# Expert layers: sorted rows without padding, a masked second pass for blocks over a boundary, all gathers ahead of the scatters

## The chip, the cores and the metric

The kernel runs on one core of a Trainium2 chip, in one launch. The metric is the device time of that launch in microseconds. A core has TensorE (PE, matmuls; PEld its weight loads), VectorE (DVE), ScalarE (ACT), GpSimd (POOL) and SyncE (SP), each with its own instruction stream; they meet by semaphores. Here POOL issues the indirect transfers and SP the direct ones.

## The reference, cut to what matters

2048 tokens of 128 features pass through eight layers. The change touches the four expert layers: the second half of the layer `_L0_ffn_ref`, used twice (top 2 of 8 experts, hidden size 256), and `_L1_ffn_ref`, used twice (top 1 of 8, hidden size 512). Everything is float32.

```python
# top 2: t = rmsnorm(x, g2)
vals, idx = top_k(softmax(t @ router_w), 2)
w = vals / sum(vals)
y_e = (silu(t @ w1[e]) * (t @ w3[e])) @ w2[e]        # for the two chosen e
x = x + sum_k w[k] * y_e[k]
# top 1: xn = layernorm(xt) * ln_g + ln_b
e = argmax(softmax(xt @ Wr + br)); gate = max(softmax(...))
y = (relu(xn @ W1[e] + b1[e]) @ W2[e] + b2[e]) * gate
```

## The kernel before, in words

The kernel is a sequence of stages, each a scope of its own with a program per engine and a barrier at its end: `load_and_normalize`, linear attention, latent attention and `experts_top2` (e21), attention, latent attention and `experts_top2` again (e22), state space, `experts_top1` (e11), window attention, `experts_top1` (e12), store. Waits are written by hand: an engine stands in its own order at each `wait_ge`, and what is behind it in that stream waits as well.

An expert stage has three parts. First the routing: PE turns the tokens and forms the logits, VectorE finds the best experts and, in `locate`, the place of each token in a list sorted by expert, padded per expert to whole blocks of 128 (`NB` blocks: 39 for top 2, 23 for top 1, the most that padding can need). PE inverts that list with one-hot products (`find`), and VectorE makes of it the index of each block's rows (`indices`, L418 to L425). `experts` gives each block's expert as an offset into the weights. Meanwhile ACT writes the normalized tokens to `tn` or `xn`, and SP stores them to `rows_x` in memory.

Then the blocks. POOL gathers the 128 rows of a block from `rows_x` by an indirect transfer into one of six slots `xg` and scatters finished blocks from one of four slots `yb` to `rows_y`; `Exchange.run` (L467) issues six gathers, and then a scatter and a gather in turn. Padding reads and writes spare rows behind the tokens. For a block PE reads the expert's offset into a register (`value_load`), turns the block (`norm_turn`, L1420), forms the hidden values (`up`, L1430: one product of 512 columns with the expert's slice of `w13`), turns them (`hidden_turn`, L1438) and forms the output (`down`, L1447, two products). ACT scales the turned block (L1482), takes silu (L1492) and copies the output to `yb` (L1498); VectorE multiplies by the gate half (L1532) and copies the turned hidden values (L1538). In top 1, ACT copies the expert's slice of W1 (L2564), the up (L2508) is four products with that copy as weights, so that hidden values come out turned, and down (L2521) is four products and a bias product (L2523). A matmul in float32 is two passes of the array.

Last, SP loads `rows_y` back in token order once all scatters have landed, VectorE forms the weighted sum, and POOL and ACT do the closing normalization.

In `load_and_normalize`, SP also clears the spare rows of `rows_x` with one transfer (L509) and waits for it before the stage ends.

Of the kernel before, what the change touches and what calls it, by code (L numbers as in the profile page):

```python
# [24 lines left out]
P = 128  # L25
# [204 lines left out]
def most_blocks(choices):  # L230

    return (choices * NT * P + E * (P - 1)) // P
# [46 lines left out]
class Places:  # L279

    def __init__(self, scope, choices):
        sb, sem, K = scope.sbuf, scope.raised, choices
        self.K, self.NB = K, most_blocks(K)
        NBK, KT = self.NB, K * NT
        self.one_hot = [sb(f"p_one_hot{k}", [P, NT, E]) for k in range(K)]
        self.chosen = sb("p_chosen", [P, E, NT], BF16)  # L290
        self.cum, self.n, self.more = sb("p_cum", [P, E * NT + 1]), sb("p_n", [P, E]), sb("p_more", [P, E, NT])
        self.blocks, self.ends, self.delta = sb("p_blocks", [P, E]), sb("p_ends", [P, E + 1]), sb("p_delta", [P, E])
        self.base, self.place = sb("p_base", [P, E, NT]), sb("p_place", [P, E, NT])
# [8 lines left out]
        self.gone, self.expert, self.at = sb("p_gone", [P, NBK, E]), sb("p_expert", [P, NBK]), sb("p_at", [P, NBK], I32)  # L302
        self.token = sb("p_token", [P, NBK])
        self.chosen_ready, self.counted = sem("chosen_ready"), sem("counted")
        self.low_ready, self.high_ready, self.tiles_ready = sem("low_ready"), sem("high_ready"), sem("tiles_ready")
        self.rows_ready, self.hot_ready = sem("rows_ready"), sem("hot_ready")
        self.found, self.index_ready, self.at_ready = sem("found"), sem("index_ready"), sem("at_ready")
# [44 lines left out]
    def locate(self, nc, dve, steps, m, ps):  # L352

        K, NBK, KT = self.K, self.NB, self.K * NT
        starts, ends, cum = self.cum[:, 0:E * NT:NT], self.cum[:, NT:E * NT + 1:NT], self.cum[:, 0:E * NT]
# [4 lines left out]
        dve.wait_ge(*steps.done(nc.vector.tensor_tensor(self.n[:], ends, starts, ALU.subtract)))  # L360
        dve.wait_ge(*steps.done(nc.vector.tensor_tensor(self.more[:], self.n[:].unsqueeze(2).to_broadcast([P, E, NT]),
                                                        m.multiples[:, 0:NT].unsqueeze(1).to_broadcast([P, E, NT]),
                                                        ALU.is_gt)))
        dve.wait_ge(*steps.done(nc.vector.tensor_reduce(self.blocks[:], self.more[:], AX.X, ALU.add)))
        dve.wait_ge(*steps.done(nc.vector.tensor_tensor_scan(self.ends[:, 1:], m.ones_wide[:, 0:E], self.blocks[:], 0.0,
                                                             ALU.mult, ALU.add)))
        dve.wait_ge(*steps.done(nc.vector.scalar_tensor_tensor(self.delta[:], self.ends[:, 0:E], float(P), starts, ALU.mult,
                                                               ALU.subtract)))
        dve.wait_ge(*steps.done(nc.vector.tensor_tensor(self.base[:], cum.rearrange("p (e t) -> p e t", e=E),
                                                        self.delta[:].unsqueeze(2).to_broadcast([P, E, NT]), ALU.add)))  # L370
        dve.wait_ge(*steps.done(nc.vector.tensor_tensor(self.place[:], ps[:, 0:E * NT].rearrange("p (e t) -> p e t", e=E),
                                                        self.base[:], ALU.add)))
# [31 lines left out]
    def experts(self, nc, dve, steps, m, unit):  # L404

        NBK = self.NB
        dve.wait_ge(*steps.done(nc.vector.tensor_tensor(
            self.gone[:], self.ends[:, 1:].unsqueeze(1).to_broadcast([P, NBK, E]),
            m.counting[:, 0:NBK].unsqueeze(2).to_broadcast([P, NBK, E]), ALU.is_le)))
        dve.wait_ge(*steps.done(nc.vector.tensor_reduce(self.expert[:], self.gone[:], AX.X, ALU.add)))  # L410
        nc.vector.tensor_scalar(self.at[:], self.expert[:], E - 1.0, float(unit), ALU.min, ALU.mult)\
          .then_inc(self.at_ready.sem, 1)
# [13 lines left out]


ROWS_X = NT * P + most_blocks(2) * P


class Exchange:

    def __init__(self, nc, scope, m, places):
        self.nc, self.m, self.places, sem = nc, m, places, scope.raised
        self.xg = [scope.sbuf(f"xg{n}", [P, D]) for n in range(SLOTS)]
        self.yb = [scope.sbuf(f"yb{n}", [P, D]) for n in range(STORES)]  # L440
# [4 lines left out]
        self.taken, self.y_ready = sem("xg_taken"), sem("yb_ready")  # L445
        self.x_stored = sem("x_stored", 16)
# [8 lines left out]
    def gather(self, pool, b):  # L455
        at = bass.IndirectOffsetOnAxis(self.places.index[:, 0, b:b + 1], 0)
        if b >= SLOTS:
            pool.wait_ge(*self.taken(b - SLOTS))
        self.nc.gpsimd.indirect_dma_start(self.xg[b % SLOTS][:], None, self.m.rows_x, at)\  # L459
            .then_inc(self.m.fetched[b % SLOTS], 16)  # L460

    def scatter(self, pool, b):
        at = bass.IndirectOffsetOnAxis(self.places.index[:, self.places.K - 1, b:b + 1], 0)
        pool.wait_ge(*self.y_ready(b))
        self.nc.gpsimd.indirect_dma_start(self.m.rows_y[0:self.places.K * ROWS_X, :], at, self.yb[b % STORES][:], None)\  # L465
            .then_inc(self.m.stored[b % STORES], 16)

    def run(self, pool):
        n = self.places.NB
# [13 lines left out]
    def store_x(self, sp, x, ready):  # L483

        tokens = self.m.rows_x[0:NT * P, :].rearrange("(t p) d -> p t d", p=P)
        for g in range(NGROUP):
            own = slice(g * GROUP, (g + 1) * GROUP)
            sp.wait_ge(*ready(g))
            sp.dma_start(tokens[:, own, :], x[:, own, :]).then_inc(self.x_stored.sem, 16)


def load_and_normalize(nc, m):

    with Scope(nc, "first") as scope:
# [5 lines left out]
        rows_cleared = scope.raised("rows_cleared", 16)  # L500
# [829 lines left out]
def experts_top2(nc, m, name):  # L1330
# [5 lines left out]
    C = F0 // P  # L1336
    with Scope(nc, name) as scope:
        sb, sem = scope.sbuf, scope.raised
        steps = Chain(scope, "steps")
        places = Places(scope, 2)  # L1340
        exchange = Exchange(nc, scope, m, places)
        fin = Layers(scope, steps)
        NBK = places.NB
        ms, var, r = sb("ms", [P, NT]), sb("var", [P, NT]), sb("r", [P, NT])
        tn = sb("tn", [P, NT, D])
# [6 lines left out]
        tT = [sb(f"tT{n}", [D, P]) for n in range(2)]  # L1352
        silu, hid, hT = ([sb(f"{w}{n}", [P, F0]) for n in range(2)] for w in ("silu", "hid", "hT"))
        both, y = sb("both", [P, NT, D]), sb("y", [P, 2, NT, D])
        bank = [scope.psum(f"bank{n}") for n in range(8)]
        ps_x, ps_h, ps_hT, ps_y = bank[0:2], bank[2:4], bank[4:6], bank[6:8]
# [5 lines left out]
        tT_ready, up_done, silu_ready, hid_ready = sem("tT_ready"), sem("up_done"), sem("silu_ready"), sem("hid_ready")  # L1362
        hT_done, hT_ready, y_done, both_ready = sem("hT_done"), sem("hT_ready"), sem("y_done"), sem("both_ready")
# [16 lines left out]
        def _(pool):  # L1380
            places.clear(nc)
# [9 lines left out]
        def _(pe):  # L1391
# [24 lines left out]
            def norm_turn(b):  # L1416
# [3 lines left out]
                nc.tensor.transpose(ps_x[b % 2][:, 0:P], exchange.xg[b % SLOTS][:], m.ident).then_inc(exchange.taken.sem, 1)  # L1420

            expert = {}

            def up(b):
                expert[b] = pe.value_load(places.at[0:1, b:b + 1], min_val=0, max_val=(E - 1) * F0)
                pe.wait_ge(*tT_ready(b))
                if b >= 2:
                    pe.wait_ge(*hid_ready(b - 2))
                w13 = m.e2_W13[:].rearrange("d e f -> d (e f)")
                nc.tensor.matmul(ps_h[b % 2][:], tT[b % 2][:], w13[:, bass.ds(expert[b] * 2, 2 * F0)], start=True, stop=True)\  # L1430
                  .then_inc(up_done.sem, 1)

            def hidden_turn(b):
                pe.wait_ge(*hid_ready(b))
                if b >= 2:
                    pe.wait_ge(*hT_ready(b - 2))
                for c in range(C):
                    last = nc.tensor.transpose(ps_hT[b % 2][:, c * P:(c + 1) * P], hid[b % 2][:, c * P:(c + 1) * P], m.ident)  # L1438
                last.then_inc(hT_done.sem, 1)

            def down(b):
                pe.wait_ge(*hT_ready(b))
                if b >= 2:
                    pe.wait_ge(*exchange.y_ready(b - 2))
                w2 = m.e2_W2[:].rearrange("f e c d -> f (e c d)")
                for c in range(C):
                    last = nc.tensor.matmul(ps_y[b % 2][:, 0:D], hT[b % 2][:, c * P:(c + 1) * P],  # L1447
                                            w2[:, bass.ds(expert[b] + c * D, D)], start=c == 0, stop=c == C - 1)
# [1670 lines left out]
```

## Time and profile before

| | us |
|---|---|
| three runs, median (lowest to highest) | 1788.86 (1785.36 to 1795.40) |
| the profiled execution | 1785.33, its span 1783.5 |
| busy PE, VectorE, ScalarE, POOL | 1283.3, 994.2, 817.8, 510.4 |
| all 124 gathers (mean) / all 124 scatters (mean) | 121.6 (0.981) / 122.1 (0.985) |
| ACT in top 2, mean of one: norm copy L1482, silu L1492, output copy L1498 | 0.372, 0.385, 0.265 |
| VectorE in top 2, mean of one: product L1532, copy L1538, weighted sum of 128 columns L1550 | 0.421, 0.418, 0.346 |
| ACT in top 1, mean of one: weight copy L2564 | 0.619 |

Times of the trace are microseconds from the start of the span. Busy is the time in which an engine had an instruction running; reads of a register, waits and address steps of the instruction streams are not counted in it. A timeline row gives start, duration, engine, line of the kernel, operation, what is written and read, and in brackets the idle time of that engine before it and what ended it.

### The profile page before, as it was taken

The numbers are of one execution on the slowest core, as the hardware profiler recorded it, in microseconds if no ns is written. First come the engines' busy times: TensorE is split into PE (matmuls) and PEld (weight loads), VectorE is DVE, ScalarE is ACT, GpSimd is POOL, SyncE is SP. The second block draws the span as 40 slices with busy tenths as digits, with TensorE's granted clock in tenths as the row PEclk, the third lists the DMA queues.
The fourth block names the chain that finished last, engine by engine and source line by source line (L and its number), as shares of the span: only waits on it lengthen the run. The fifth ranks groups of instructions, "written<-read, shape, count | busy, mean of one in ns | idle before, by whom it ended". The sixth has DMA issues, their size and how long they took to land. (4 is left out here: it accounts for less than half of the span.)

```text
span 1783.5 us, 32350 instructions
## 1 busy us (share of the span) xinstructions
PE 1283.3 (72%) x10064; PEld 834.2 (47%) x10064; DVE 994.2 (56%) x3542; ACT 817.8 (46%) x2139; POOL 510.4 (29%) x793
## 2 busy tenths in 40 slices
PE   3999768888477299999995888857715665944394
PEld 2666434445244166666662444434413444922283
DVE  2666556775532476776774766653235855248522
ACT  2455335554232376666661555523225523734264
POOL 1111121111376101111113111127731323724474
PEclk9999959997698699999996899959967866967587
DMA  5000030000111410000000000011120001100012
GB/s 192 12 12 12 21 119 7 6 6 0 43 52 42 139 35 3 3 3 6 3 1 9 8 6 6 3 33 48 48 59 1 2 1 37 52 28 0 24 49 68
DMA packets 54653, 53.59 MB, mean 30 GB/s; under 512 B 7833, under 2 KB 46241, under 8 KB 54561
## 3 DMA queue, kind: packets, MB, share of 16 engines
q1 hardware_dynamic: 46624, 36.18, 6.6%
q0 software_dynamic: 7936, 16.27, 3.1%
q8 instruction: 47, 0.77, 0.2%
q14 instruction: 46, 0.37, 0.1%
HBM read 30.34 MB, written 15.93 MB: 26 GB/s over the span
## 5 line engine op out<-in xcount | busy, mean ns | idle before, releaser
L459 POOL DMA_INDIRECT e_xg<-rows_x,e_p_index x124 | 121.6, 981 | 115.9 <-DVE e_p_index L425 79.4
L1133 ACT ACTIVATE lt_wts<-lt_psum_keys 128x768 f32<-128x768 f32 x128 | 104.2, 814 | 93.7 <-PE lt_psum_keys L972 93.7
L465 POOL DMA_INDIRECT rows_y<-e_yb,e_p_index x124 | 122.1, 985 | 73.6 <-issue 30.2
L1430 PE MATMUL e_psum_bank<-e_W,e_tT 128*128 x156 | 93.1, 680 | 43.6 <-ACT e_tT L1482 41.0
L1532 DVE TENSOR_TENSOR e_hid<-e_silu,e_psum_bank 128x256 f32<-128x256 f32 x78 | 32.9, 421 | 152.2 <-ACT e_silu L1492 152.2
L1248 DVE TENSOR_REDUCE lt_mx<-lt_psum_rows 128x2 f32<-128x256 f32 x136 | 57.3, 421 | 106.2 <-PE lt_psum_rows L972 106.0
L1857 ACT ACTIVATE at_wts<-at_masked,at_nmax 128x128 f32<-128x128 f32 (+1 forms) x256 | 112.7, 449 | 0.4 <-DVE at_nmax L1937 0.4
L1945 DVE COPY at_wtsT<-at_psum_turned 128x384 f32<-128x384 f32 x128 | 65.4, 552 | 69.1 <-PE at_psum_turned L1699 69.1
L1848 ACT ACTIVATE at_sizes<-at_psum_bank 128x384 f32<-128x384 f32 x128 | 55.8, 488 | 91.6 <-PE at_psum_bank L1664 91.2
L1249 DVE TENSOR_REDUCE lt_mx<-lt_psum_rows 128x2 f32<-128x512 f32 x136 | 92.5, 680 | 0.0
L1498 ACT COPY e_yb<-e_psum_bank 128x128 f32<-128x128 f32 x78 | 20.7, 265 | 141.1 <-PE e_psum_bank L1447 141.1
L1937 DVE CUSTOM_DVE_ANT_0 at_masked<-at_sizes,consts 128x128 f32<-128x128 f32 (+1 forms) x256 | 78.7, 363 | 0.0
L2634 DVE TENSOR_SCALAR e_hT<-e_psum_bank,e_b 128x128 f32<-128x128 f32 x92 | 28.0, 346 | 88.1 <-PE e_psum_bank L2508 88.1
L1602 POOL TENSOR_TENSOR at_idle<-eps,minus_one 128x1 f32<-128x1 f32 x32 | 6.1, 190 | 246.1 <-DVE at_rtotal L1951 246.1
L1011 PE MATMUL lt_psum_pv<-lt_wts,lt_vz 128*32 128x256 f32 (+1 forms) x1024 | 60.6, 358 | 11.3 <-DVE tokens L1277 11.3
L891 POOL TENSOR_TENSOR lt_split<-lt_rest,lt_split 128x256 bf16<-128x256 f32 x20 | 13.3, 667 | 175.3 <-DVE lt_split L1233 175.3
L1699 PE MATMUL at_psum_turned<-consts,at_wts 128*128 128x128 f32 x384 | 54.7, 279 | 11.6 <-DVE at_v L1928 6.5
L731 ACT ACTIVATE la_expo<-la_psum_bank 128x512 f32<-128x512 f32 x64 | 39.8, 622 | 49.3 <-PE la_psum_bank L655 24.9
L972 PE MATMUL lt_psum_rows<-mask_q,ident_bf 128*128 128x256 bf16 x272 | 57.2, 295 | 0.0
L1699 PEld LDWEIGHTS at_psum_turned<-consts,at_wts 128*128 128x128 f32 x384 | 40.8, 140 | 34.6 <-issue 20.0
L1716 PE MATMUL at_psum_o<-at_wtsT,at_v 128*64 128x256 f32 (+1 forms) x512 | 55.8, 339 | 0.7 <-DVE at_oT L1956 0.5
L965 PE MATMUL lt_psum_rows<-lt_kT,lt_qT 24*128 24x128 bf16 x272 | 32.1, 232 | 30.1 <-DVE lt_mx L1249 19.9
(443 smaller groups left out, 3603.6 us busy)
## 6 DMA issues: line engine op xcount, KB each, us to landing
e_y<-rows_y SPq DMA_DIRECT2D x24, 256.0 KB, 4.1
lt_xin<-tokens SPq DMA_DIRECT2D x20, 128.0 KB, 2.0
rows_x<-tokens SPq DMA_DIRECT2D x1, 2496.0 KB, 14.3
e_W<-in_L_ffn_w SPq DMA_DIRECT2D x2, 1024.0 KB, 7.2
rows_x<-e_tn SPq DMA_DIRECT2D x8, 256.0 KB, 2.3
e_W<-in_L_ffn_W SPq DMA_DIRECT2D x1, 2048.0 KB
rows_x<-e_xn SPq DMA_DIRECT2D x8, 256.0 KB, 2.3
e_xg<-rows_x,e_p_index POOLq DMA_INDIRECT x124, 2.5
```

The lines of the kernel that those rows point to most:

```text
L459: self.nc.gpsimd.indirect_dma_start(self.xg[b % SLOTS][:], None, self.m.rows_x, at)\
L465: self.nc.gpsimd.indirect_dma_start(self.m.rows_y[0:self.places.K * ROWS_X, :], at, self.yb[b % STORES][:], None)\
L972: last = nc.tensor.matmul(diagonal, m.ident_bf[:], mask[:, 0:P].unsqueeze(1).to_broadcast([P, 2, P]), start=False, stop=True)
L1011: last = nc.tensor.matmul(out, vz[parity][:, t, g * HG + j, :], w[j][:, src], start=t == 0, stop=t == 1)
L1133: nc.scalar.activation(wts[:, n % 4, :, :], key_unit[:, :, 0:3 * P], ACT.Exp, scale=float(DL) ** -0.5).then_inc(key_free.sem, 1)
L1248: nc.vector.tensor_reduce(mx[:, 0, two], unit[:, :, 0:P], AX.X, ALU.max)
L1249: nc.vector.tensor_reduce(mx[:, 1, two], unit[:, :, P:3 * P], AX.X, ALU.max).then_inc(max_free.sem, 1)
L1430: nc.tensor.matmul(ps_h[b % 2][:], tT[b % 2][:], w13[:, bass.ds(expert[b] * 2, 2 * F0)], start=True, stop=True)\
L1699: last = nc.tensor.transpose(turned[h][:, b * P:(b + 1) * P], wts[:, 2 * n % 4 + h, b * P:(b + 1) * P], m.ident)
L1857: last = nc.scalar.activation(wts[:, 2 * n % 4 + h, part], masked[:, 2 * n % 4 + h, part], ACT.Exp, bias=nmax[:, t, 2 * n + h:2 * n + h + ...
L1937: last = nc.vector.tensor_tensor_reduce(masked[:, 2 * n % 4 + h, part], sizes[:, 2 * n % 4 + h, part], m.mask_rows[:, part], -1.0, -NEG, A ...
L1945: last = nc.vector.tensor_copy(wtsT[:, 2 * n % 4 + h, :], turned[h][:, 0:3 * P])
```

## The change

`Places` no longer pads. The tokens' places are their ranks in the list sorted by expert, so there are `NB` = 32 blocks (top 2) or 16 (top 1). A block may hold rows of several experts; each pair of a block and an expert in it is a unit, at most `NU` = `NB` + 7 (39 or 23). `units` computes for each unit its expert's offset (`at`) and its block's (`at_block`), and `masks` a column per unit that is one on the rows of that expert. `units` stands behind `indices`; `experts`, which stood ahead, is gone. PE waits for both tables before its first block.

`Exchange` has room for all blocks: `xg` and `acc` hold `NB` x 128 columns. POOL clears `acc` at the start of the stage, issues all gathers (each waits for the one six before it to have landed) and then all scatters from `acc`. The turned, normalized block is written over `xg`, and the buffers of the row stores and of the loaded result share these tiles.

A unit's down goes to PSUM, and VectorE adds it, times the mask, to the block's slice of `acc` (`add`), whose address it reads into a register. PE reads two registers for a unit: the block's offset in up, the expert's in down. In top 2, ACT copies the expert's `w13` slice for each unit, up becomes four products of 128 columns with it as weights, and the hidden turn with its copy and ACT's output copy go. In top 1, up and down keep their products, ACT's output copy goes, and the masked add comes. The transfer that cleared the spare rows goes.

```diff
 class Places:
-        self.K, self.NB = K, most_blocks(K)
+        self.K, self.NB, self.unit = K, K * NT, unit
+        self.NU = self.NB + CROSSED
...
-    def clear(self, nc):
+    def clear(self, nc, acc):
...
-        nc.gpsimd.memset(self.ends[:, 0:1], 0.0).then_inc(self.cleared.sem, 1)
+        nc.gpsimd.memset(acc, 0.0).then_inc(self.cleared.sem, 1)
...
     def locate(self, nc, dve, steps, m, ps):
-        ... n, more, blocks, ends, delta, base: six operations
         dve.wait_ge(*steps.done(nc.vector.tensor_tensor(self.place[:], ps[:, 0:E * NT].rearrange("p (e t) -> p e t", e=E),
-                                                        self.base[:], ALU.add)))
+                                                        self.cum[:, 0:E * NT].rearrange("p (e t) -> p e t", e=E), ALU.add)))
...
+    def units(self, nc, dve, steps, m):
+        after(nc.vector.tensor_tensor(self.past[:], mid(m.multiples[:, 1:NBK + 1], [P, E, NBK]), last(ends, [P, E, NBK]), ALU.is_le))
+        after(nc.vector.tensor_reduce(self.full[:], self.past[:], AX.X, ALU.add))
+        after(nc.vector.scalar_tensor_tensor(self.split[:], self.full[:], float(P), ends, ALU.mult, ALU.is_lt))
+        after(nc.vector.tensor_tensor_scan(self.before[:], m.ones_wide[:, 0:E], self.split[:], 0.0, ALU.mult, ALU.add))
+        after(nc.vector.tensor_tensor(self.begin[:], self.full[:], self.before[:], ALU.add))
+        ... gone, again, expert
+        nc.vector.tensor_scalar(self.at[:], self.expert[:], float(self.unit), None, ALU.mult).then_inc(self.at_ready.sem, 1)
+        ... repeats, block
+        nc.vector.tensor_scalar(self.at_block[:], self.block[:], NBK - 1.0, float(D), ALU.min, ALU.mult).then_inc(self.units_ready.sem, 1)
...
+    def masks(self, nc, dve, steps, m):
+        ... end, spot, passed, owner, mask: five operations
...
 class Exchange:
     def gather(self, pool, b):
         if b >= SLOTS:
-            pool.wait_ge(*self.taken(b - SLOTS))
+            pool.wait_ge(*self.fetched(b - SLOTS))
...
     def scatter(self, pool, b):
-        pool.wait_ge(*self.y_ready(b))
+        if b >= STORES:
+            pool.wait_ge(*self.stored(b - STORES))
+        pool.wait_ge(*self.added(min(b + CROSSED, self.places.NU - 1)))
...
     def run(self, pool):
-        for b in range(min(SLOTS, n)):
+        for b in range(self.places.NB):
             self.gather(pool, b)
-        for b in range(n):
+        for b in range(self.places.NB):
             self.scatter(pool, b)
-            if b + SLOTS < n:
-                self.gather(pool, b + SLOTS)
...
+    def add(self, dve, b, ps_y, y_done):
+        at = dve.value_load(self.places.at_block[0:1, b:b + 1], min_val=0, max_val=(self.places.NB - 1) * D)
+        dve.wait_ge(*y_done(b))
+        if b:
+            dve.wait_ge(*self.added(b - 1))
+        own = acc[:, bass.ds(at, D)]
+        self.nc.vector.scalar_tensor_tensor(own, ps_y[b % 2][:, 0:D], self.places.mask[:, b:b + 1], own, ALU.mult, ALU.add)\
+            .then_inc(self.added.sem, 1)
...
 def load_and_normalize(nc, m):
-            sp.wait_ge(m.constants, 1)
-            spare = m.rows_x[NT * P:, :].rearrange("(b p) d -> p b d", p=P)
-            sp.dma_start(spare, m.XN_behind[:, 0:1, :].to_broadcast([P, most_blocks(2), D])).then_inc(rows_cleared.sem, 16)
-            sp.wait_ge(*rows_cleared(0, 16))
...
 def experts_top2(nc, m, name):
+    LAG, DEPTH = 2, 3
...
+            def up(u):
+                rows = pe.value_load(places.at_block[0:1, u:u + 1], min_val=0, max_val=(NBK - 1) * P)
+                if u < NBK:
+                    pe.wait_ge(*tT_ready(u))
+                if u >= DEPTH:
+                    pe.wait_ge(*hT_ready(u - DEPTH))
+                pe.wait_ge(*w13_ready(u))
+                for c in range(2 * C):
+                    last = nc.tensor.matmul(ps_h[u % DEPTH][:, c * P:(c + 1) * P], w13[u % 2][:, c * P:(c + 1) * P],
+                                            tT[:, bass.ds(rows, P)], start=True, stop=True)
+                last.then_inc(up_done.sem, 1)
+
+            def down(u):
+                expert = pe.value_load(places.at[0:1, u:u + 1], min_val=0, max_val=(E - 1) * F0)
+                pe.wait_ge(*hT_ready(u))
+                if u >= 2:
+                    pe.wait_ge(*exchange.added(u - 2))
...
             pe.wait_ge(*places.at_ready(0))
+            pe.wait_ge(*places.units_ready(0))
             norm_turn(0)
-            for b in range(NBK + 2):
...
+            for u in range(NU + LAG):
+                if u + 1 < NBK:
+                    norm_turn(u + 1)
+                if u < NU:
+                    up(u)
+                if u >= LAG:
+                    down(u - LAG)
...
+            def weights(u):
+                expert = act.value_load(places.at[0:1, u:u + 1], min_val=0, max_val=(E - 1) * F0)
+                if u >= 2:
+                    act.wait_ge(*up_done(u - 2))
+                nc.scalar.copy(w13[u % 2][:], m.e2_W13[:].rearrange("d e f -> d (e f)")[:, bass.ds(expert * 2, 2 * F0)])\
+                  .then_inc(w13_ready.sem, 1)
```

## Rows read from the trace of the kernel before

**Rows 1.** Busy time by engine (number of instructions), granted PE clock, in three stretches.
```profile
468.00:480.00 12.00, 7.28 (x19) 3.63 (x19) 2.81 (x8) 3.53 (x9) 5.93 (x6) 0.59 0.12 33
480.00:566.00 86.00, 66.43 (x303) 39.90 (x304) 26.90 (x70) 26.97 (x101) 65.77 (x67) 1.00 0.17 51
1503.00:1564.00 61.00, 58.83 (x437) 52.69 (x437) 14.65 (x47) 42.27 (x114) 42.41 (x44) 0.95 0.16 48
```
Columns: stretch, its length, busy PE, PEld, VectorE, ScalarE, POOL, granted clock, DMA share, GB/s.

**Rows 2.** Timeline of POOL in the first top 2 stage.
```profile
468.23 1.21 POOL L459 DMA_INDIRECT e_xg<-rows_x,e_p_index  x1 [24.71 <-DVE e_p_index L425]
469.75 0.95 POOL L459 DMA_INDIRECT e_xg<-rows_x,e_p_index  x1 [0.30 <-issue]
471.00 0.94 POOL L459 DMA_INDIRECT e_xg<-rows_x,e_p_index  x1 [0.30 <-issue]
...
481.35 1.20 POOL L459 DMA_INDIRECT e_xg<-rows_x,e_p_index  x1 [0.30 <-issue]
482.85 0.99 POOL L465 DMA_INDIRECT rows_y<-e_yb,e_p_index  x1 [0.30 <-issue]
484.15 0.97 POOL L459 DMA_INDIRECT e_xg<-rows_x,e_p_index  x1 [0.30 <-issue]
...
579.55 0.97 POOL L465 DMA_INDIRECT rows_y<-e_yb,e_p_index  x1 [0.30 <-issue]
```

**Rows 3.** Lines L1425, L1430, L1447 within 519.9:522.55 (last row: L1425 everywhere).
```profile
L1425 PEldq TENSOR_LOAD <-e_p_at x1: 336/336/336, 520.1 to 520.1; - x1
L1430 PEldq FUSED_REGOPS  x1: 46/46/46, 520.9 to 520.9; - x1
L1447 PEldq FUSED_REGOPS  x2: 42/44/46, 521.8 to 521.9; - x2
L1447 PE MATMUL e_psum_bank<-e_W,e_hT x7: 274/275/276, 519.6 to 522.5; 128*128 x7
...
L1425 PEldq TENSOR_LOAD <-e_p_at x78: 297/306/497, 472.2 to 1297.8; - x78
```
Columns: line, engine (PEldq is PE's instruction stream), operation, count, shortest/median/longest in ns, first and last start in us. A TENSOR_LOAD is the read of a register, a FUSED_REGOPS an address formed from it.

**Rows 4.** Timeline of PE in the first top 2 stage.
```profile
473.23 2.07 PE L1430 MATMUL e_psum_bank<-e_W,e_tT 128*128 x2 [0.50 <-ACT e_tT L1482]
...
522.16 0.61 PE L1447 MATMUL e_psum_bank<-e_W,e_hT 128*128 x4
```

**Rows 5.** Timeline of VectorE ahead of the first gather of that stage.
```profile
452.38 0.17 DVE L360 TENSOR_TENSOR e_p_n<-e_p_cum 128x8 f32<-128x8 f32 x1
...
453.98 0.29 DVE L371 TENSOR_TENSOR e_p_place<-e_psum_bank,e_p_base 128x128 f32<-128x128 f32 x1
...
456.79 1.45 DVE L389 TENSOR_TENSOR e_p_cols<-e_p_high,consts 128x1248 bf16<-128x1248 f32 x1
...
466.07 0.48 DVE L407 TENSOR_TENSOR e_p_gone<-e_p_ends,consts 128x312 f32<-128x312 f32 x1
...
467.76 0.17 DVE L425 CAST e_p_index<-e_p_token 128x39 uint32<-128x39 f32 x1
```

**Rows 6.** A clearing on POOL (L590, another stage); the scale chain of the first top 2 stage.
```profile
L590 POOL MEMSET la_qn<- x1: 1805/1805/1805, 25.7 to 25.7; 128x2048 f32 x1
...
440.61 2.91 POOL L1385 TENSOR_TENSOR e_r<-e_var,minus_half 128x16 f32<-128x16 f32 x1
...
447.09 0.29 DVE L1512 TENSOR_TENSOR e_lg<-e_psum_bank,e_r 128x128 f32<-128x128 f32 x1 [6.86 <-PE e_psum_bank L1404]
```

**Rows 7.** Timelines of SP and VectorE at the end of the first stage.
```profile
9.56 0.43 SPq L509 DMA_DIRECT2D rows_x<-tokens  x1
24.30 0.57 SPq L597 DMA_DIRECT2D la_xin<-tokens  x1
...
15.07 4.19 DVE L539 TENSOR_SCALAR tokens<-tokens,first_mv,first_rstd 128x128 f32<-128x128 f32 x16 [3.10 <-POOL first_rstd L525]
```

**Rows 8.** Timeline of PE at the first blocks of the first top 1 stage.
```profile
1505.04 0.47 PE L2496 MATMUL e_psum_bank<-consts,e_xg 128*128 128x128 f32 x1 [0.86 <-DMA e_xg<-rows_x,e_p_index]
```

More of the change, by code:

```diff
@@ new lines, in masks @@
+    def masks(self, nc, dve, steps, m):
+        NU, after = self.NU, lambda instruction: dve.wait_ge(*steps.done(instruction))
+        ends = self.cum[:, NT:E * NT + 1:NT]
+        steps.done(nc.vector.tensor_scalar(self.end[:], ends, float(NT * P), None, ALU.add))
+        after(nc.vector.scalar_tensor_tensor(self.spot[:], self.repeats[:], -float(P), m.spare_rows[:, 0:NU], ALU.mult, ALU.add))
+        after(nc.vector.tensor_tensor(self.passed[:], self.end[:].unsqueeze(1).to_broadcast([P, NU, E]),
+                                      self.spot[:].unsqueeze(2).to_broadcast([P, NU, E]), ALU.is_le))
+        after(nc.vector.tensor_reduce(self.owner[:], self.passed[:], AX.X, ALU.add))
+        after(nc.vector.tensor_tensor(self.mask[:], self.owner[:], self.expert[:], ALU.is_equal))
@@ L1380, in _ @@
         def _(pool):
-            places.clear(nc)
+            places.clear(nc, exchange.acc[:])
             pool.wait_ge(*ms_ready(0))
@@ L1419, in norm_turn @@
                     pe.wait_ge(*tT_ready(b - 2))
[L1420 to L1436, printed above, removed]
-                for c in range(C):
[L1438 to L1448, printed above, removed]
+                nc.tensor.transpose(ps_x[b % 2][:, 0:P], exchange.xg[:, b, :], m.ident).then_inc(x_turned.sem, 1)
@@ new lines, in down @@
+            def down(u):
[3 more added lines that the diff above has]
+                    pe.wait_ge(*exchange.added(u - 2))
+                for c in range(C):
+                    last = nc.tensor.matmul(ps_y[u % 2][:, 0:D], hT[u % DEPTH][:, c * P:(c + 1) * P],
+                                            w2[:, bass.ds(expert + c * D, D)], start=c == 0, stop=c == C - 1)
@@ L1520, in _ @@
             places.locate(nc, dve, steps, m, ps_y[1])
-            places.experts(nc, dve, steps, m, F0)
             places.indices(nc, dve, steps, m, ps_h[0])
+            places.units(nc, dve, steps, m)
+            places.masks(nc, dve, steps, m)
             dve.wait_ge(*ex_ready(0))
@@ L2524, in down @@
                   .then_inc(y_done.sem, 1)
             pe.wait_ge(*places.at_ready(0))
+            pe.wait_ge(*places.units_ready(0))
             pe.wait_ge(*b1_ready(0))
             norm_turn(0)
-            for b in range(NBK + 1):
-                if b + 1 < NBK:
-                    norm_turn(b + 1)
-                if b < NBK:
-                    up(b)
-                if b >= 1:
-                    down(b - 1)
+            for u in range(NU + 1):
+                if u + 1 < NBK:
+                    norm_turn(u + 1)
+                if u < NU:
+                    up(u)
+                if u >= 1:
+                    down(u - 1)
@@ L2610, in _ @@
             places.locate(nc, dve, steps, m, ps_y[1])
-            places.experts(nc, dve, steps, m, F1)
             dve.wait_ge(*ex_ready(0))
@@ L2627, in _ @@
             dve.wait_ge(*b1_ready(0))
-            for b in range(NBK):
-                dve.wait_ge(*up_done(b))
-                if b >= 2:
-                    dve.wait_ge(*y_done(b - 2))
-                for c in range(2):
-                    own = slice(c * P, (c + 1) * P)
-                    last = nc.vector.tensor_scalar(hT[b % 2][:, own], ps_hT[b % 2][0][:, own], b1[:, c, b:b + 1], 0.0, ALU.add,
-                                                   ALU.max)
-                last.then_inc(hT_ready.sem, 1)
+            places.masks(nc, dve, steps, m)
+            for u in range(NU + 1):
+                if u < NU:
+                    dve.wait_ge(*up_done(u))
+                    if u >= 2:
+                        dve.wait_ge(*y_done(u - 2))
+                    for c in range(2):
+                        own = slice(c * P, (c + 1) * P)
+                        last = nc.vector.tensor_scalar(hT[u % 2][:, own], ps_hT[u % 2][0][:, own], b1[:, c, u:u + 1], 0.0,
+                                                       ALU.add, ALU.max)
+                    last.then_inc(hT_ready.sem, 1)
+                if u >= 1:
+                    exchange.add(dve, u - 1, ps_y, y_done)
             for g in range(NGROUP):
```

284 lines of the change are left out of this document (129 added, 155 removed).

## The prediction

> **What bounds the kernel now.** I read the busy shares first (no engine is full over the whole span), then the costliest groups, where the 124 gathers and 124 scatters of the four expert stages lead, and from there the stages by themselves. In the first top 2 stage the stretch of 86 us in which its blocks run has POOL busy for 65.8 us, PE for 66.4 at full granted clock, VectorE and ScalarE for 27 each [rows 1]. PE's figure is no proof of a bound: its timeline has gaps. POOL's rows decide: a gather and a scatter follow each other with only 0.30 us of issue between them, 1.30 and 1.28 us apart [rows 2], so a block costs 2.57 us of POOL, and PE's two-pass up, two turns and down, 2.5 us apart, wait for it. From the first gather at 468.23 to the end of the last scatter at 580.52 [rows 2] are 112.3 us; from the index ready at 467.93 [rows 5], 112.6. The second top 2 stage has the same pattern. In the top 1 stages POOL has slack (42.4 of 61 us) and PE has none (58.8) [rows 1]: there a block costs PE 2.46 us.
>
> The sum is made against the profiled execution, 1785.3 us (span 1783.5), which is 3.5 below the median of the three runs, 1788.9. Differences below 0.5% (9 us) count as no change.
>
> **Top 2: POOL after the change.** 32 gathers and 32 scatters stand in place of 39 and 39. Gathers in a burst are 1.25 us apart (469.75 to 471.00), a scatter takes 1.30 [rows 2]: 32 x 1.25 + 32 x 1.30 = 81.6 us from the first gather. Landings are no limit, as a gather waits for the one six before it, 7.5 us back.
>
> **Top 2: TensorE's array.** The up becomes four products of 128 columns. Passes of 128 columns start 0.111 us apart: (0.61 - 0.275)/3 in the row of four passes [rows 3, 4]. Up 8 passes (0.89), down 4 (0.44), norm_turn some 0.17: 1.5 us for a unit. 39 units x 1.5 = 58: not the bound. The hidden turns and the copy behind them go, and cost nothing now or then.
>
> **Top 2: ScalarE and VectorE.** ScalarE has a weight copy new (0.62 where top 1 has it), silu (0.39) and the norm copy (0.37) stay, y's copy goes: 1.4 us. VectorE has one product (0.42) and the masked add (0.35, as its product of 128 columns at the end of the stage; the durations stand in the table of the profile) behind a register read of 0.7: 1.5. Both fit beside PE. The chain from up u-1 over silu, norm copy and weight copy to up u+1 takes some 2 us of ScalarE and allows 1.5 per unit.
>
> **Top 2: TensorE's sequencer is the term that I take.** Today a block reads one register. The row of one block: the register read begins at 520.1, the wait between lies inside, the address step comes at 520.9, and a further address is 0.1 behind the one before it (521.8, 521.9) [rows 3]. So a read with one wait and one address costs 0.9. After, a unit has two reads: up 0.9, plus 0.1 for its further wait; down 0.9 plus 0.1 for the second address; norm_turn's wait 0.1 to 0.2. That gives 2.1 to 2.3; I take 2.2, and 2.05 for the last seven, which turn nothing. Up's four products share one slice, so I count one address step. 32 x 2.2 + 7 x 2.05 = 84.8 us, more than POOL's 81.6: PE's instruction stream, not its array, is what ends last, and the scatters, which run freely at first, are paced by the adds at the end.
>
> Around it: before, the first up starts 5.3 us after the index [rows 4, 5]. After, PE also waits for the unit tables: twelve chained operations at 0.2 to 0.5, about 3.6 us, beside the first gathers' landing (3.3), then the turns; I take 5.5. While the clock is low (0.59 in the 12 us at the start [rows 1]) the array needs 3.0 for a unit, two units or so: 1.5. Behind the last down: its passes, the add, 0.3 issue and a scatter: 2.1. The first read lies in the 5.5 already (0.9). 5.5 + 84.8 - 0.9 + 1.5 + 2.1 = 93.0 from the index, against 112.6: 19.6 saved.
>
> **The index earlier.** Six operations of locate go: 452.38 to 453.98, 1.60 us. The three products over 39 columns (1.45 each [rows 5]) shrink with 32/39: 0.8. The experts' three operations leave the space before the index; PE's find ends soon after the row masks, so 0.4 of it counts. 2.8. Against it stands the clearing of acc on POOL ahead of the scale chain: 4096 elements at 1.80 per 2048, 3.6 us [rows 6]. The scale of 2.91 then ends near 447.0 instead of 443.5 [rows 6]; the logits' product that wants it starts only at 447.09 in this stage, so it costs 0 to 0.1, and about 0.4 in the second, where there is less room. Net 2.7 and 2.4. The row stores behind it still land ten us ahead of the gathers. The first top 2 stage wins 22.3, the second, 1 us shorter today, 21: together 43.
>
> **Top 1.** PE's array work per unit stays 2.46, less 0.17 for seven units that turn nothing: -1.1. Its sequencer has two reads, four addresses of down and more waits: 1.0 + 1.2 + 0.3 = 2.5. So the two limits meet; 16 x 2.5 + 7 x 2.35 = 56.5 against 23 x 2.46 = 56.6. At the front the index comes 2.7 earlier, the tables add 3.0 ahead of the bias, so PE's first turn moves by +0.3; the second turn's wait for its gather, 0.86 idle [rows 8], goes. +0.3 - 0.9 - 0.1 = -0.7 per stage, bounds -2 (array alone) and +3 (2.65 per unit). Two stages: -1.5.
>
> **The start.** The 2496 KB transfer is issued at 9.56 and the next stage begins at 24.30, while VectorE's last operation ends at 15.07 + 4.19 = 19.26 [rows 7]. SP waited for the transfer; without it VectorE ends last, and the start comes 4.5 earlier. Its weights for the next stage were issued earlier on the same queue and get bandwidth back, so nothing new is late.
>
> **Sum.** 1785.3 - 43.3 - 1.5 - 4.5 = 1736 us.
>
> The Trainium skill, DMA: Bandwidth & Descriptors, section Latency and other measured facts, puts the floor of a tensor_load at about 600 ns. The 78 reads of this trace have a median of 306 ns and a maximum of 497 [rows 3], so here the trace differs, and the sum uses the row. By the page, a unit would cost 0.6 more, in all 124 units 74 us: an estimate of 1810, slower than before.
>
> The Trainium skill, SBUF — State Buffer, section SBUF: two separate sides, says that VectorE and GpSimd share one port pair, and that a VectorE operation with two SBUF inputs holds off a GpSimd operation that reads SBUF. A gather beside such a sum took 1.20 in place of 0.97 [rows 2], so the trace agrees in direction. By it the tables, which now run beside the first gathers, cost POOL 2 to 5 us.
>
> **Rivals.**
> (a) The reads hide better than I count (the sequencer goes ahead while waits are met), and POOL stays the bound: 82 us and 1 for slow gathers, saving 30 + 2.5 per stage. 1785.3 - 64 - 4.5 - 3 = 1713. For it: POOL's time is measured to a few per cent, and PE's array has 0.7 us per unit to spare. Against it: the rows of one block add up to more. 15%.
> (b) The address register isn't kept, and each of up's products takes its own step: 3 x 0.12 per unit, 124 units, 46 us: 1782, no change. Top 1 then loses 8 per stage, and top 2 keeps 7. For it: each of down's products has its own step; against: their addresses differ. 7%.
> (c) Slower: PE's array stands still during the second read of a unit, because the matmuls queued ahead of it don't cover it. The place is between up and down; the price one read, 0.7 us, in 124 units: 87 us, 1823. It decides from 0.40 us per unit (49/124) against the whole gain, from 0.47 to be measurably slower. Against it: the first unit's second read runs while an up's passes still do, and in top 1 down's 1.4 us lie queued. For it: a wait for hT or an add stands in the same stream, and a late one exposes the read behind it. The price by the slowest read in the rows (0.19 more, twice) would be 47 us, 1783. 6% for slower than 1794.
>
> **How the numbers follow.** The forecast (2.1 to 2.35 per unit: 1727 to 1751) has 62%; (a) 15%; (b) 7%; (c) 6%; between forecast and (b), where a unit costs 2.35 to 2.5, 10%: 1751 to 1768, still faster. Faster by over 0.5% (below 1776): 62 + 15 + 10 = 87%. Within 0.5%: 7%. Slower: 6%. The range takes in (a) and the in-between: 1712 to 1768.
>
> **What would show it.** Right: ups of the top 2 stages 2.1 to 2.3 us apart with array idle between them and register reads in that idle time; gathers 1.25 apart without a gap; the last scatters waiting for adds; the index at about 465 less the start's 4.5; the next stage after the first beginning near 19.8; top 1 blocks at 2.45 to 2.55. Wrong: scatters back to back to the end (a), four address steps per up (b), reads longer than 0.5 us or an array idle in top 1 (c), or a stage in which VectorE's add makes PE wait.

## The result: 1724.6 us, and where the time went

Four runs of the changed kernel have a median of 1724.56 us (1721.80 to 1725.85), against 1787.11 for the kernel before (four runs on the same chip). The ratio is 0.965, 95% interval 0.962 to 0.968. The forecast was 1736 with a range of 1712 to 1768. The profiled execution took 1723.7 us, span 1721.9. Lengths of stages, here and below, come from the one profiled execution of each kernel.

The stages follow each other with a barrier, so the two traces can be laid side by side stage by stage. Each length runs from the first operation of a stage to the first of the next; the parts of an expert stage end at its first gather and at the end of its last scatter.

| us | before | after | difference | forecast |
|---|---|---|---|---|
| first stage | 24.30 | 19.52 | -4.8 | -4.5 |
| first top 2 stage | 171.3 | 144.3 | -26.9 | -22.3 |
| - to the first gather | 31.56 | 28.77 | -2.8 | -2.7 |
| - gathers to last scatter | 112.29 | 89.22 | -23.1 | -19.6 |
| - behind the last scatter | 27.41 | 26.33 | -1.1 | 0 |
| second top 2 stage | 169.9 | 143.6 | -26.3 | -21 |
| top 1 stages | 107.0, 108.2 | 105.4, 105.3 | -1.5, -3.0 | -0.7, -0.7 |
| all other stages together | | | +1.0 | 0 |

The costliest groups of the page after (line, engine, operation, tiles and count; busy us, mean ns; idle time before it and what ended most of it):

```profile
L475 POOL DMA_INDIRECT rows_y<-e_acc,e_p_index x96 | 93.2, 970 | 96.6 <-DVE e_acc L506 83.0
L467 POOL DMA_INDIRECT e_xg<-rows_x,e_p_index x96 | 94.2, 981 | 90.1 <-DVE e_p_index L438 62.1
L1448 PE MATMUL e_psum_bank<-e_xg,e_w 128*128 x624 | 93.9, 296 | 22.9 <-DVE e_hT L1545 14.1
```

The scatters' line of the page before:

```profile
L465 POOL DMA_INDIRECT rows_y<-e_yb,e_p_index x124 | 122.1, 985 | 73.6 <-issue 30.2
```

96 gathers and 96 scatters stand in place of 124 each, at nearly the same mean. The idle time ahead of a scatter was 0.59 us on average over the four stages (73.6 / 124) and is 1.01 (96.6 / 96), and 83 of the 96.6 us end with VectorE's add. POOL waits now. The block part of the first top 2 stage and of the first top 1 stage (columns as in [rows 1]):

```profile
472.90:545.00 72.10, 60.88 (x453) 52.56 (x451) 28.56 (x74) 45.07 (x98) 49.46 (x52) 1.00 0.17 49
1446.00:1504.00 58.00, 57.49 (x425) 51.82 (x426) 22.72 (x73) 33.62 (x84) 24.56 (x26) 0.96 0.11 32
```

POOL was busy 76% of this part before [rows 1] and is busy 69% now; PE has 84% in top 2 and 99% in top 1. What the busy time can't show is PE's instruction stream. POOL's timeline in the first top 2 stage:

```profile
462.46 0.95 POOL L467 DMA_INDIRECT e_xg<-rows_x,e_p_index  x1 [0.30 <-issue]
463.71 0.94 POOL L467 DMA_INDIRECT e_xg<-rows_x,e_p_index  x1 [0.30 <-issue]
464.96 1.05 POOL L467 DMA_INDIRECT e_xg<-rows_x,e_p_index  x1 [0.30 <-issue]
...
501.82 1.00 POOL L475 DMA_INDIRECT rows_y<-e_acc,e_p_index  x1 [0.30 <-issue]
503.13 0.98 POOL L475 DMA_INDIRECT rows_y<-e_acc,e_p_index  x1 [0.30 <-issue]
...
526.91 0.96 POOL L475 DMA_INDIRECT rows_y<-e_acc,e_p_index  x1 [1.12 <-DVE e_acc L506]
528.95 0.97 POOL L475 DMA_INDIRECT rows_y<-e_acc,e_p_index  x1 [1.08 <-DVE e_acc L506]
...
549.19 0.97 POOL L475 DMA_INDIRECT rows_y<-e_acc,e_p_index  x1 [0.30 <-issue]
```

These answer to [rows 2]. Gathers run 1.25 apart, then scatters 1.28 apart, until at 526 they have used up the finished blocks; from there they come about 2.0 apart, one for each add. So the pace is set elsewhere, and PE's rows show where. First PE's timeline, then its instruction stream (the reads' lines within 520 to 525 us, columns as in [rows 3]):

```profile
519.16 1.15 PE L1448 MATMUL e_psum_bank<-e_xg,e_w 128*128 x8 [0.30 <-DVE e_hT L1545]
520.18 0.71 PE L1458 MATMUL e_psum_bank<-e_W,e_hT 128*128 x4
521.30 1.15 PE L1448 MATMUL e_psum_bank<-e_xg,e_w 128*128 x8 [0.30 <-DVE e_hT L1545]
```

```profile
L1441 PEldq TENSOR_LOAD <-e_p_at_block x3: 297/301/310, 520.5 to 524.6; - x3
L1441 PEldq FUSED_REGOPS  x3: 151/151/151, 520.8 to 524.9; - x3
L1453 PEldq TENSOR_LOAD <-e_p_at x2: 295/296/297, 521.3 to 523.4; - x2
L1448 PEldq FUSED_REGOPS  x2: 37/37/37, 521.2 to 523.3; - x2
```

One unit's reads, up's (L1441) and down's (L1453), begin at 520.5 and 521.3. Three of up's reads start between 520.5 and 524.6, so a unit takes 2.05 us of the stream. Up has one address step per unit (L1448), not four. The gap of 0.30 ahead of each up is put down to VectorE's product, but up waits for a product three units back, which had long been done; the stream simply reaches the up then. Whether that reading is right is what the first three experiments ask.

### The profile page after: what moved, and what is told of

Same layout as the page of the kernel before. It is cut to its first block and busy times, and to the rows that moved or that the text cites. A ratio compares the mean times of both kernels' runs of the same rounds, so it can differ in the third digit from the quotient of the medians.

```text
span 1721.9 us, 33869 instructions
## 1 busy us (share of the span) xinstructions
PE 1258.8 (73%) x10348; PEld 858.7 (50%) x10348; DVE 1016.5 (59%) x3618; ACT 837.4 (49%) x2065; POOL 464.1 (27%) x737
## 5 line engine op out<-in xcount | busy, mean ns | idle before, releaser
L1261 DVE TENSOR_REDUCE lt_mx<-lt_psum_rows 128x2 f32<-128x256 f32 x136 | 57.3, 421 | 107.2 <-PE lt_psum_rows L985 107.0
L475 POOL DMA_INDIRECT rows_y<-e_acc,e_p_index x96 | 93.2, 970 | 96.6 <-DVE e_acc L506 83.0
L467 POOL DMA_INDIRECT e_xg<-rows_x,e_p_index x96 | 94.2, 981 | 90.1 <-DVE e_p_index L438 62.1
L1448 PE MATMUL e_psum_bank<-e_xg,e_w 128*128 x624 | 93.9, 296 | 22.9 <-DVE e_hT L1545 14.1
L1448 PEld LDWEIGHTS e_psum_bank<-e_xg,e_w 128*128 128x128 f32 x624 | 80.0, 201 | 39.0 <-issue 39.0
L506 DVE SCALAR_TENSOR_TENSOR e_acc<-e_psum_bank,e_p_mask,e_acc 128x128 f32 x124 | 43.4, 350 | 90.0 <-PE e_psum_bank L2533 57.2
L1497 ACT COPY e_w<-e_W 128x512 f32 x78 | 48.2, 618 | 55.6 <-issue 38.7
L1545 DVE TENSOR_TENSOR e_hT<-e_silu,e_psum_bank 128x256 f32<-128x256 f32 x78 | 32.8, 421 | 64.4 <-ACT e_silu L1511 37.4
L273 ACT ACTIVATE tokens<-tokens,e_f_shift,e_f_rstd 128x128 f32<-128x128 f32 x64 | 26.3, 482 | 71.3 <-POOL e_f_shift L266 71.3
```

Of the source, the lines that this page charges most:

```text
L467: self.nc.gpsimd.indirect_dma_start(self.xg[:, b, :], None, self.m.rows_x, at)\
L1261: nc.vector.tensor_reduce(mx[:, 0, two], unit[:, :, 0:P], AX.X, ALU.max)
L1448: last = nc.tensor.matmul(ps_h[u % DEPTH][:, c * P:(c + 1) * P], w13[u % 2][:, c * P:(c + 1) * P], tT[:, bass.ds(rows, P)], start=True, st ...
```

## Experiments

Theory: in top 2 PE's instruction stream, with two register reads for a unit, sets the pace; POOL's 82 us come next; in top 1 the array sets it. Rivals: the array or ScalarE's weight copy sets the 2.05 us, or POOL bounds the stage.

**Without the second read.**

```diff
 def down(u):
-    expert = pe.value_load(places.at[0:1, u:u + 1], ...)
...
-        w2[:, bass.ds(expert + c * D, D)]
+        w2[:, c * D:(c + 1) * D]
```

> The changed kernel without the second register read of a unit: down takes expert 0's weights at a fixed address in all four expert stages (which expert's W2 is used is left out), so its read and its address steps go from PE's instruction stream. Theory (PE's instruction stream sets the pace of the top 2 stages): the stream's 2.05 us per unit falls to about 1.15, the array's 1.5 or POOL takes over; from the first gather to the end of the last scatter 89 us becomes 82 to 84 in each top 2 stage (32 gathers at 1.25 and 32 scatters at 1.27 cannot be faster), 10 to 14 us in all. In top 1 the array sets 2.46 per unit, so those stages stay within 1 us. Rival (the array, or ScalarE's weight copy, already sets the 2.05): both kinds of stage stay within 1 us.

1713.3 us in one run. From first gather to last scatter: 81.2 and 81.6 us in the top 2 stages, 67.5 and 67.1 in top 1 (67.0 and 66.8 with the read). POOL's timeline near the end of the first top 2 stage shows the new bound, scatters with nothing but issue between them:

```profile
535.49 0.97 POOL L475 DMA_INDIRECT rows_y<-e_acc,e_p_index  x1 [0.30 <-issue]
536.76 0.97 POOL L475 DMA_INDIRECT rows_y<-e_acc,e_p_index  x1 [0.30 <-issue]
```

So the read, with the address steps that went with it, was what POOL waited for, and below it lies POOL's own 81 us. The totals of single runs carry movements of stages that no edit touched (the second latent attention took 213.7 us in the changed kernel and 221.2 in this run), so the stages decide.

**A third read.**

```diff
 def down(u):
     expert = pe.value_load(places.at[0:1, u:u + 1], ...)
+    pe.value_load(places.at_block[0:1, u:u + 1], ...)
```

> The changed kernel with a third register read of a unit on PE, whose value nobody uses, in all four expert stages. Theory (instruction stream): in top 2 each unit grows by the read's 0.65 to 0.70, 2.05 to about 2.72, so 25 to 27 us per stage; in top 1 the stream's own 2.37 (one read to the next of the same kind) becomes about 3.05 and passes the array's 2.46, 12 to 15 us per stage; 75 to 85 us in all. Rival (array or ScalarE bound, reads hidden): under 5 us in top 2 and nothing in top 1.

1799.2 us in one run: 113.1 and 114.0 us in top 2 (+23.9, +25.0, a little under the 25 to 27 expected) and 79.7 and 79.8 in top 1 (+12.7, +13.0). PE's ups in the first top 2 stage:

```profile
521.54 1.15 PE L1448 MATMUL e_psum_bank<-e_xg,e_w 128*128 x8 [0.34 <-issue]
...
524.23 1.15 PE L1448 MATMUL e_psum_bank<-e_xg,e_w 128*128 x8 [0.35 <-issue]
```

2.69 apart: a read costs 0.64 us when nothing covers it. In top 1 the median step goes from 2.46 to 3.04, by a little less than the read: the stream had lain just under the array there, at about 2.40 (3.04 less 0.64). Together with the first experiment the rivals (array, ScalarE) fall for top 2, since neither moves with a read on PE.

**The read done by ScalarE, which makes it anyway.**

```diff
+def weights_down(u, expert):          # ScalarE, the register of weights(u)
+    if u >= 4:
+        act.wait_ge(*y_done(u - 4))
+    nc.scalar.copy(w2[u % 4], e2_W2[:, bass.ds(expert, F0)]).then_inc(w2_ready.sem, 1)
...
 def down(u):
-    expert = pe.value_load(places.at[0:1, u:u + 1], ...)
+    pe.wait_ge(*w2_ready(u))
...
-        w2[:, bass.ds(expert + c * D, D)]
+        w2[u % 4][:, c * D:(c + 1) * D]
```

> The changed kernel in which, in top 2, ScalarE also copies the unit's slice of w2 (128x256, from the register that it has read anyway), and PE's down takes the copy at a fixed address: PE reads one register per unit. Nothing is left out. Theory (instruction stream): the unit falls from 2.05 to 1.5 to 1.75 us (array 1.5, ScalarE's copies 0.6 and 0.4 with silu and norm some 1.7), POOL then bounds the stage at 82 to 84 us in place of 89; 5 to 7 us per top 2 stage, 10 to 14 in all, about 1712 us. Rival (ScalarE is as near its limit as PE): its added copy keeps the unit at 2.0 or above, no gain, or a loss of some us.

1713.4 us (four runs, 1709.7 to 1717.8), ratio to the kernel before 0.958 (0.955 to 0.961). The top 2 stretches are 81.2 and 81.8. PE's ups and POOL's scatters in the first top 2 stage:

```profile
512.19 1.15 PE L1449 MATMUL e_psum_bank<-e_xg,e_w 128*128 x8
513.18 0.61 PE L1459 MATMUL e_psum_bank<-e_xT,e_hT 128*128 128x128 f32 x4
...
513.74 1.08 PE L1449 MATMUL e_psum_bank<-e_xg,e_w 128*128 x8
...
542.37 0.97 POOL L475 DMA_INDIRECT rows_y<-e_acc,e_p_index  x1 [0.30 <-issue]
543.64 0.97 POOL L475 DMA_INDIRECT rows_y<-e_acc,e_p_index  x1 [0.30 <-issue]
```

The ups come 1.55 and 1.70 apart in turn, and PE is busy for 49.3 of the 50 us from 480 to 530: that is the array's pace, 1.6 where the forecast had 1.5. ScalarE is busy for 45.0 of the same 50 us, so the copy just fits. POOL ends last.

**A drain between gathers and scatters.** In all four expert stages the part behind the last scatter became 1.1 to 1.3 us shorter (the table has the first), which no step had forecast. A stage ends with a drain on every engine, and POOL's is the last to end. Its rows of before and of after (top 2 and top 1 stage):

```profile
L1337 POOLq DRAIN  x2: 6691/6692/6692, 601.0 to 1326.4; - x2
...
L2406 POOLq DRAIN  x2: 4071/4071/4071, 1580.0 to 1773.4; - x2
```

```profile
L1351 POOLq DRAIN  x2: 5547/5548/5549, 570.7 to 1270.5; - x2
...
L2415 POOLq DRAIN  x2: 2929/2929/2929, 1521.8 to 1713.2; - x2
```

6.69, 5.55, 4.07 and 2.93 us with 78, 64, 46 and 32 indirect transfers in the stage: a straight line, 0.33 us and 0.0815 for each.

```diff
 for b in range(self.places.NB):
     self.gather(pool, b)
+pool.drain()
 for b in range(self.places.NB):
     self.scatter(pool, b)
```

> The changed kernel with a drain instruction on POOL between its last gather and its first scatter in all four expert stages. The drain that ends a stage on POOL stands on the path to the next stage and took 6.69, 4.07 us with 78, 46 indirect transfers in the stage before the change and 5.55, 2.93 us with 64, 32 after: 0.33 + 0.0815 per transfer. Theory (a drain pays for the indirect transfers issued since the last one): the one between takes 2.9 us (1.6 in top 1), beside work that POOL has time for, and the last one falls to 2.9 (top 2) and 1.6 (top 1): 2.6 + 2.6 + 1.3 + 1.3 = 7.8 us less, about 1717 us. Rival (the last drain pays for what the whole stage did, or the drain between holds up the scatters): the last ones stay at 5.55 and 2.93, 0 to 3 us more in all.

1722.3 us (1719.7 to 1724.4), ratio 0.964 (0.961 to 0.967): the total can't tell it from the changed kernel, but the stages can. The drains at the stages' ends:

```profile
L1352 POOLq DRAIN  x2: 2924/2926/2929, 568.6 to 1271.4; - x2
L1352 ACTq DRAIN  x2: 1659/1659/1659, 568.8 to 1271.7; - x2
...
L2416 POOLq DRAIN  x2: 1612/1613/1614, 1519.9 to 1710.1; - x2
L2416 ACTq DRAIN  x2: 1661/1661/1661, 1520.1 to 1710.4; - x2
```

2.93 and 1.61, as expected: a drain pays for the transfers issued since the last one. Behind the last scatter the stages are shorter by 2.6, 2.7, 0.9 and 1.0. In top 1 that is less than the 1.3 by which POOL's drain fell, because ScalarE's own drain (from 1520.1, 1.66 long) now ends after POOL's (1519.9, 1.61). The stretch up to the last scatter stays at 89.1 in top 2; in the second top 1 stage it is 0.8 longer.

**POOL's old order.**

```diff
-for b in range(NB): self.gather(pool, b)
-for b in range(NB): self.scatter(pool, b)
+for b in range(12): self.gather(pool, b)      # top 2 alone
+for b in range(NB):
+    self.scatter(pool, b)
+    if b + 12 < NB: self.gather(pool, b + 12)
```

> The changed kernel with POOL's order put back in the two top 2 stages: twelve gathers first, and then a scatter and a gather in turn, as before the change (top 1 keeps all gathers first). Nothing else is touched. Theory (order matters: a scatter now waits for the add seven units on, and a gather queued behind it waits too): POOL is paced at 2.57 us a pair from about the tenth pair on, and PE then waits for gathers; from the first gather to the end of the last scatter about 100 to 108 us in place of 89, with PE waits on the gathered rows; 22 to 38 us over both stages. Rival (PE's instruction stream alone is the bound, POOL's 82 us of work fit in any order): within 2 us of 89.

Six gathers stood ahead before the change, twelve here. The direction holds, the size doesn't: 137.1 and 136.7 us, 1829.8 in all, slower than the kernel before. PE's waits in 485 to 575 us of the first top 2 stage (what it waited for, us in total, times, longest), and the timeline of one round:

```profile
PE e_psum_bank L1438 <- DMA e_xg<-rows_x,e_p_index: 29.8, 10, 3.9
```

```profile
513.88 0.35 DVE L509 SCALAR_TENSOR_TENSOR e_acc<-e_psum_bank,e_p_mask,e_acc 128x128 f32 x1 [0.39 <-PE e_psum_bank L1461]
515.01 0.99 POOL L475 DMA_INDIRECT rows_y<-e_acc,e_p_index  x1 [4.25 <-DVE e_acc L509]
516.30 0.97 POOL L467 DMA_INDIRECT e_xg<-rows_x,e_p_index  x1 [0.30 <-issue]
...
518.74 0.33 PE L1438 MATMUL e_psum_bank<-consts,e_xg 128*128 128x128 f32 x1 [2.74 <-DMA e_xg<-rows_x,e_p_index]
```

An add frees a scatter, the gather behind it follows, its rows land, PE turns them, and the add of an earlier unit that stands behind that turn in PE's order frees the next scatter. I had counted POOL's pace in this ring (2.57 a pair) and left out the ring's latency: the ups of the first stage alternate 2.9 and some 6 us apart, two units for each trip of about 9 us. The ten waits of 3.0 us on average are not all of it: while PE waits, its granted clock falls (0.99 from 471 to 485 us, 0.73 from 485 to 575), and ups inside the ring take up to 2.07 us in place of 1.15. Behind scatters that wait for an add seven units on, twelve gathers ahead are too few; how many would do was not tried.

**The clearing transfer put back.**

```diff
 def load_and_normalize(nc, m):
+    sp.dma_start(spare, ...to_broadcast([P, 39, D])).then_inc(rows_cleared.sem, 16)
+    sp.wait_ge(*rows_cleared(0, 16))
```

> The changed kernel with the clearing transfer of 2496 KB and SP's wait for it put back in the first stage (rows_x has its spare rows again). Theory (SP's wait ended the first stage): the next stage begins at about 24.3 in place of 19.5, 4.8 us later, and nothing behind it changes its length by that. Rival (the first stage ends with VectorE and ScalarE work that is slower beside the transfer, or the next stage waits for its weights anyway): less than 2 us in the start of linear attention's own products.

```profile
9.54 0.43 SPq L527 DMA_DIRECT2D rows_x<-tokens  x1
24.27 0.57 SPq L615 DMA_DIRECT2D la_xin<-tokens  x1
```

SP's timeline: the next stage begins at 24.27 again ([rows 7]: 24.30), 4.76 later than in the changed kernel. The total of that one run is 1733.4; the rest of the difference to the changed kernel lies in stages that no edit touched (linear attention 1.0 longer, attention 1.0, the second latent attention 2.9) and that move so between executions.

**Copied w2 and drains in all stages.** The last two kernels put the edits above together.

> The kernel in which ScalarE copies w2 in top 2, with the drain on POOL between gathers and scatters in all four expert stages. There POOL is the bound of the top 2 stages. Theory (a drain pays only where POOL has time): in top 2 the stretch from first gather to last scatter grows by the drain between, 81.2 and 81.8 to about 84, and the last drain falls from 5.55 to 2.92: zero within 0.5 us; in top 1 POOL waits for PE, the stretch stays at 67 and the last drain falls from 2.93 to 1.61. Rival (the drain between hides in POOL's waits in top 2 as well): the stretch stays below 82.5 there and each top 2 stage wins 2 us or more.

1707.8 us in one run. In top 2 the stretch grows to 84.5 and 85.3 (81.2 and 81.8 without the drain), and the last drain falls to 2.93, which makes the part behind the last scatter 2.8 and 2.9 shorter. So 0.5 us is lost in each stage. In top 1 the stretch is 66.6 and 67.1. Here a drain pays where POOL waits for others and costs time where POOL is the bound.

**The best version.** Over the kernel with the copied w2: the drain in top 1 alone, and

```diff
 pe.wait_ge(*places.units_ready(0))
-pe.wait_ge(*b1_ready(0))
 norm_turn(0)
...
+    if u == 1:
+        pe.wait_ge(*b1_ready(0))
     if u >= 1:
         down(u - 1)
```

> Three edits over the changed kernel, nothing left out: in top 2 ScalarE copies w2 so that PE reads one register per unit; in top 1 the drain between gathers and scatters; in top 1 PE waits for the biases before its first down instead of before its first turn. Theory: the w2 copy 12 us in all, the drain 1.3 per top 1 stage, the earlier first up about 2 per top 1 stage (first turn when the first gather has landed, 3.5 us after it begins, in place of 5.9): about 1706 us. Rival (top 1's start is set by ScalarE's first weight copy, 2.7 us after the first gather, and its wait for the biases): under 0.5 us per top 1 stage from the third edit, about 1710.

1706.2 us (four runs, 1702.3 to 1708.6), ratio to the kernel before 0.954 (0.951 to 0.958), below the changed kernel's 0.965 (0.962 to 0.968). From the kernel with the copied w2 alone (0.955 to 0.961) the total doesn't separate it; the top 1 stages do, 103.6 and 102.7 us against 106.1 and 105.4. PE's first up of the first top 1 stage:

```profile
1433.40 2.07 PE L2530 MATMUL e_psum_bank<-e_xg,e_w 128*128 x8 [0.37 <-issue]
```

It comes 4.9 us after the first gather (1428.48), 7.0 in the changed kernel (1447.17, gather 1440.17). The stretches of the two stages shrink by 1.0 and 1.5 only. ScalarE still waits for the biases ahead of its second norm copy, which sets the second up back by 0.2 and 0.3 us. In the first stage most of the rest goes to the clock: PE is busy without a gap from 1434 on, but the granted clock is 0.50 (1.2 GHz) until 1438 and 0.78 from 1438 to 1440, so that the third up comes only 1.0 earlier behind the first gather than in the changed kernel. There PE's first turn came at 1446.1, and the clock was 0.50 from 1446 to 1450 and 0.82 from 1450 to 1452.

## Why the forecast was right, and where it was short

- **The total: inside the range, below the part of it that had 62%.** 1724.6 us lies under 1727 to 1751, as the unit's 2.04 us lies under 2.1 to 2.35. The mechanism was the one described; the sum was about 12 us too high, from several terms of both signs. Part of the closeness is luck: the end behind the last up was too short and made up for some of what the unit's price had too much.
- **The bound moves from POOL to PE's instruction stream: right.** Taking a read away gives 7 to 8 us per top 2 stage, adding one costs 24 to 25. Rival (a), POOL as the bound, is what the kernel turns into once a read is gone: 81 to 82 us, the 82 that it was priced at. Rival (b) is wrong: one address step for an up. Rival (c) didn't come: with two reads per unit PE is busy for 57.5 of 58.0 us in top 1, and even with three a top 1 unit grows by 0.58 only.
- **The unit's price: mis-sized, the step at fault.** 2.2 taken, 2.04 measured on average (1.97 for the last seven, 2.05 taken). It was added up from starts that a row gives to 0.1 us, and each wait was counted as a step of its own, where two waits share one instruction: in the unit that begins at 520.46, up took 0.86 of the stream (1.0 in the sum), down 1.06 (1.0) and the next turn's wait 0.13. From the first up to the last up 77.0 us were measured against 81.9 by the sum (83.9 less the two downs behind the last up).
- **1.5 us for the low clock at the start: not there.** The first ups follow each other by 2.08, 1.92, 1.93 and 1.73 us although the granted clock is 0.50 from 466 to 470: the first two units have no down yet, so the array, busy without a gap from 468 to 472, keeps up.
- **The end behind the last up: 3 us too short.** 7.1 measured (543.11 to 550.16) against 4.1. The last down waits for its own up, silu and product, and the last three scatters then follow 1.27 apart, 2.6 us behind the last add. These three errors leave 3.5 us of the 4.6 by which the first top 2 stage beat its forecast.
- **The drain: a term missing.** 14 indirect transfers fewer in each expert stage, 1.14 us each time, 4.6 us in all. The trace of before had the row; it isn't counted as busy time, and the sum ended a stage's gain at the last scatter.
- **The index 2.7 us earlier: right** (2.8 in both top 2 stages). The clearing of acc took 3.52 us (3.6 by [rows 6]) and delayed nothing: the routing has room for it.
- **The start: right**, -4.8 against -4.5, and put back by one transfer.
- **Top 1:** 2.46 per unit and 2.39 for the last seven (2.5 and 2.35). The index is 2.8 earlier. The stretch is 1.1 to 2.4 us longer: since the tables now lie behind the index, the first up comes 7.0 us behind the first gather in place of 5.1 (1.9 later, 3.0 in the forecast), and 6.2 us lie between the last up and the end of the last scatter in place of 5.5. 2.3 us of the 4.5 gained are the two drains.
- **Two slips in the rivals' sums** change nothing: (a) subtracts 64 where twice 32.5 is 65, and (b)'s 3 x 0.12 in 124 units are 45 us, not 46.

The reads have a median of 301 ns in the changed kernel as well (78 of L1441, 296 to 492). The Trainium skill (DMA: Bandwidth & Descriptors, Latency and other measured facts) has about 600 ns as the floor of a tensor_load; the trace differs, and so the 1810 us that this floor gave did not come. But the price of a read that nothing hides is near the page's figure: 0.64 us with its address arithmetic, of which the load is half.

In the top 2 stages the gathers beside the tables took up to 1.21 us against 0.94, those beside VectorE's first residual sums and adds up to 1.46, and all 32 of them 40.9 and 41.7 us where 32 x 1.25 is 40.0. The Trainium skill (SBUF — State Buffer, SBUF: two separate sides) states that a VectorE operation with two SBUF inputs and a GpSimd operation that reads SBUF hold each other off; the trace agrees in direction, at 0.9 to 1.7 us in all, less than the 2 to 5 that the forecast gave the tables alone. POOL wasn't the bound, and it cost nothing.

## What to carry to other kernels

When a loop's busy shares leave every engine free, price the instruction stream: register reads, waits and address steps of one round, from the first start to the same start of the next round; an engine that has read a register already is the one to make the copy. Ahead of giving up an order of transfers, follow the ring that it closes: its latency counts, not only the pace of the busiest engine. And end a stage's sum at the first operation of the next stage, not at the last useful one.

## Not expected of the hardware

POOL's drain at the end of a stage costs 0.0815 us for each indirect transfer issued since the drain before it, and 0.33 besides (four points on one line, and 2.93 and 1.61 us for 32 and 16 transfers once a drain stood in between). It can be moved to a place where POOL waits. A register read on PE cost 0.64 us of its stream with 0.30 us of load.
